# First loads and layernorm in smaller pieces, bias products moved, and 36 matmuls on ones at the start

**Trace summary.** The page is one execution under the profiler, slowest core; times in us unless marked ns, Lnnn a source line. Parts: engine busy times, 40 slices in busy tenths (PEclk is TensorE's granted clock), DMA queues, the critical chain, the costliest instruction groups (busy, mean ns, idle before and its releaser), DMA issues.

```text
span 406.8 us, 7945 instructions
## 1 busy us (share of the span) xinstructions
PE 380.4 (94%) x2273; PEld 329.4 (81%) x2273; DVE 300.1 (74%) x726; ACT 177.9 (44%) x312; POOL 278.0 (68%) x316
## 2 busy tenths in 40 slices
PE   1999989989999999999999999999999999999980
PEld 1788869878898898998987877788888888888870
DVE  4777867979578898786887787777766676676761
ACT  1385494545536535555356346643232233333310
POOL 4643867995485965957758670798997742676775
PEclk9899999999999999999999999999999999999996
DMA  6970659859589697697695995877775722322254
GB/s 216 294 281 27 209 164 383 249 202 290 175 305 282 190 335 241 221 301 231 217 300 166 402 353 201 293 266 267 274 271 170 271 81 67 91 89 70 70 155 148
DMA packets 54006, 89.65 MB, mean 220 GB/s; under 512 B 4130, under 2 KB 34274, under 8 KB 52940
## 3 DMA queue, kind: packets, MB, share of 16 engines
q1 hardware_dynamic: 43432, 75.64, 56.1%
q10 hardware_dynamic: 8420, 7.72, 5.9%
q0 software_dynamic: 2112, 5.77, 4.6%
HBM read 56.24 MB, written 32.88 MB: 219 GB/s over the span
## 4 chain that ended last, share of the span: by engine, by line
PE 80%; DVE 8%; issue 4%; POOL 3%; DMA 2%; ACT 1%; POOLq 0%; ACTq 0%; DVEq 0%
PE ps L1323 29%; PE ps L1013 29%; PE ps L1217 6%; PE ps L1219 3%; PE ps L1366 3%; PE ps L1165 3%; DVE acc L1447 2%; PE ps L1298 2%; PE ps L1067 1%; DMA x<-in_x 1%; DMA expert_out<-ysum 1%; PE ps L1175 1%; DVE stats L1406 1%; DVE probs L1604 1%; PE ps L1073 1%
## 5 line engine op out<-in xcount | busy, mean ns | idle before, releaser
L603 POOL TENSOR_TENSOR lo<-raw,hi 128x512 fp32r<-128x512 f32 x60 | 78.4, 1338 | 53.1 <-DVE acc L1447 48.7
L1323 PE MATMUL ps<-weights,bT_hi 128*128 (+1 forms) x232 | 72.4, 393 | 0.0
L1013 PE MATMUL ps<-hi,w1T_lo 128*128 128x512 f32 x128 | 52.5, 410 | 1.1 <-DVE w1T_lo L1388 1.0
L1013 PE MATMUL ps<-hi,w1T_hi 128*128 128x512 f32 x128 | 50.3, 393 | 0.0
L1323 PEld LDWEIGHTS ps<-weights,bT_hi 128*128 128x128 f32 x232 | 43.8, 189 | 7.5
L1013 PE MATMUL ps<-lo,w1T_hi 128*128 128x512 f32 x128 | 49.9, 390 | 0.0
L1323 PE MATMUL ps<-weights,bT_lo 128*128 (+1 forms) x116 | 48.4, 417 | 0.8 <-issue 0.8
L1217 PE MATMUL ps<-v,pT_hi 128*128 128x256 f32 (+3 forms) x242 | 44.9, 287 | 0.7 <-DVE pT_lo L1388 0.7
L1447 DVE SCALAR_TENSOR_TENSOR acc<-raw,b1T,acc 128x512 f32<-128x512 f32 x48 | 42.0, 875 | 1.5
L1323 PE MATMUL ps<-weights,gT_hi 128*128 (+1 forms) x232 | 42.6, 281 | 0.0
L745 ACT ACTIVATE bT_hi<-ps 128x256 fp32r<-128x256 f32 x29 | 11.1, 384 | 67.5 <-PE ps L1298 50.2
(11 more groups left out here) (227 smaller groups left out, 964.9 us busy)
## 6 DMA issues: line engine op xcount, KB each, us to landing
expert_rows<-zeros SPq DMA_DIRECT2D x11, 1024.0 KB, 10.3
raw<-in_L_ffn_wg SPq DMA_DIRECT2D x8, 1024.0 KB, 6.6
raw<-in_L_ffn_wv SPq DMA_DIRECT2D x8, 1024.0 KB, 7.1
products<-ring SPq DMA_DIRECT2D x28, 256.0 KB, 6.2
landed<-products SPq DMA_DIRECT2D x7, 1024.0 KB, 7.9
adj_sb<-in_adj SPq DMA_DIRECT2D x10, 677.0 KB
bias<-biases SPq DMA_DIRECT2D x8, 640.0 KB, 5.7
w1raw<-in_L_ffn_w SPq DMA_DIRECT2D x8, 512.0 KB, 5.3
```

The lines of the kernel that those rows point to most:

```text
L603: G.tensor_tensor(lo[j % RAWS][:, k, :], raw[j % RAWS][:, k, :], r32(hi[j % HIS][:, k, :]), ALU.subtract).then_inc(m_lo, 1)
L1013: last = nc.tensor.matmul(o, a, b, start=begins and n == 0, stop=ends and n == len(m) - 1)
L1323: last = nc.tensor.matmul(o, stationary[i][:, k, :], part(e, ats[j] + k * width, width), start=n == 0, stop=n == len(m) - 1)
```

**Old kernel.**

| | before |
|---|---|
| median of 3 runs (lowest to highest) | 413.25 us (411.39 to 414.8) |
| the profiled execution's own time, and its span | 408.56 us, 406.8 us |
| TensorE matmul busy | 380.4 us (94%) |
| VectorE busy | 300.1 us (74%) |
| GpSimd busy | 278.0 us (68%) |
| ScalarE busy | 177.9 us (44%) |
| mean granted TensorE clock | 0.987 of full speed |

**Reference program.**

```python
xn = layernorm(x)
q, k, v = xn @ Wq.T + bq, xn @ Wk.T + bk, xn @ Wv.T + bv
a = q @ k.T / sqrt(256) + adj + adj
x = x + softmax(a) @ v
xf = layernorm(x)
probs = softmax(xf @ router_w + router_b)            # top 2 of 8
h = einsum('td,edh->teh', xf, w1) + b1
gated = silu(h @ wg + bg) * (h @ wv + bv)
x = x + sum over the two chosen experts of gate * (gated @ w2 + b2)
```

**Modification.** All of it acts in the beginning.

- Loads: x comes in four pieces (two, two, four, three tiles), Wq is issued from SyncE's queue behind the first two, and the two biases come ahead of Wv and Wk. SyncE no longer waits for Wq and Wk before it issues w1 and the first expert matrix.
- Layernorm: the Newton steps are done for four tiles at a time, the first group on VectorE in ten operations where there were fourteen for eight tiles, the others on GpSimd. The statistics of the second and third group come behind the value rows of tiles 0 and 2. GpSimd takes tiles 0, 2 and 3 and all later ones, ScalarE takes tile 1.
- TensorE: 36 matmuls of a 128 x 128 bf16 tile of ones with itself into a bank that nothing uses then, ahead of everything else; the bias transpose ahead of Wv's; the bias products straight behind Wq's product, ahead of the first transposes of x; the transposes of tiles 4 and 5 between the two halves of the first query product.
- ScalarE copies the turned biases (VectorE did), and the copy of Wq's product comes behind tile 0's value rows.

```diff
-    FIRST = 2
-
-    FACTORS = [(0, 2 * PER), (2 * PER, TILES - 2 * PER)]
+    LOADS = [(0, PER // 2), (PER // 2, PER - PER // 2)] + GROUPS[1:]
...
         def factors_of(g):
-            t0, n = FACTORS[g]
+            t0, n = GROUPS[g]
             return [mv[:, t0:t0 + n, 0], mv[:, t0:t0 + n, 1]] + [rs[:, i, t0:t0 + n] for i in range(4)]
 
-        def finish_factors(wait_ge, engine, g, queue):
-
-            mean, _, var, y, tmp, shift = factors_of(g)
-            count = 14 * g
-
-            def step(ins):
-                nonlocal count
-                count += 1
-                ins.then_inc(newton1, 1)
-                wait_ge(newton1, count)
...
-            queue.sem_inc(factors_done)
+        ROWS_SCALED = 9
+
+        def scaled(g):
+            return ROWS_SCALED + 1 + 12 * g if g else ROWS_SCALED
+
+        def rows_ready(wait_ge, t):
+            if t == 1:
+                wait_ge(xn_done, 1)
+            else:
+                wait_ge(xn_last_done, max(t, 1))
...
-            for g, (t0, n) in enumerate(GROUPS):
+            def load_x(i):
+                t0, n = LOADS[i]
                 whole = n if t0 + n < TILES else n - 1
                 sp.dma_start(x1[:, t0:t0 + whole, :],
                              x[t0 * P:(t0 + whole) * P, :].rearrange("(t p) d -> p t d", p=P)
-                             ).then_inc(x_in[g], 16)
+                             ).then_inc(x_in[i], 16)
+
+            load_x(0)
+            load_x(1)
+            sp.dma_start(wq_raw[:, :, :], Wq.rearrange("(k p) d -> p k d", p=P)).then_inc(wqk_in, 16)
+            load_x(2)
+            load_x(3)
             sp.dma_start(x1[:LAST, TILES - 1, :], x[(TILES - 1) * P:N, :]).then_inc(x_in[-1], 16)
             sp.dma_start(b1rows[:, :], b1.rearrange("e (k p) -> (e k) p", p=P)).then_inc(b1_in, 16)
 
-            sp.wait_ge(wqk_in, 32)
             load_w1(0)
...
             def x_rows(t):
                 w = width(t)
-                G.tensor_scalar(xn2_all[:w, t, :], x1[:w, t, :], rs[:w, 1, t:t + 1], rs[:w, 3, t:t + 1],
-                                ALU.mult, ALU.add).then_inc(xn_last_done, 1)
+                G.tensor_scalar(xn2_all[:w, t, :], x1[:w, t, :], mv[:w, t, 0:1], rs[:w, 1, t:t + 1],
+                                ALU.subtract, ALU.mult).then_inc(xn_last_done, 1)
+
+            def group_rows(g):
+                _, _, half, y, tmp, _ = factors_of(g)
+                count = scaled(g - 1) if g > 1 else ROWS_SCALED + 1
+
+                def step(ins):
+                    nonlocal count
+                    count += 1
+                    ins.then_inc(newton1, 1)
+                    pool.wait_ge(newton1, count)
+                pool.wait_ge(rough1, 2 * g + 2)
+                for _ in range(3):
+                    step(G.tensor_tensor(tmp, y, half, ALU.mult))
+                    step(G.tensor_tensor(tmp, tmp, y, ALU.mult))
+                    step(G.tensor_scalar(tmp, tmp, 1.5, None, ALU.add))
+                    step(G.tensor_tensor(y, tmp, y, ALU.mult))
+                t0, n = GROUPS[g]
+                for t in range(t0, t0 + n):
+                    x_rows(t)
 
             pool.wait_ge(consts, 15)
-            pool.wait_ge(factors_done, 1)
-            for t in range(FIRST, 2 * PER):
+            pool.wait_ge(cleared, 7)
+            G.tensor_tensor(bqk_each[:, :], bqk[:, 0, :], wk_raw[:, :, D], ALU.mult).then_inc(bqk_mult, 1)
+            pool.wait_ge(newton1, scaled(0))
+            for t in (0, *range(2, PER)):
                 x_rows(t)
-            finish_factors(pool.wait_ge, G, 1, pool)
-            pool.wait_ge(factors_done, 2)
-            for t in range(2 * PER, TILES):
-                x_rows(t)
+            group_rows(1)
+            group_rows(2)
...
-            act.dma_start(wv_raw[:, :, :], Wv.rearrange("(k p) d -> p k d", p=P)).then_inc(wv_in, 16)
             act.dma_start(bias_rows[0:KD, :], bk.rearrange("(k p) -> k p", p=P)).then_inc(bq_in, 16)
             act.dma_start(bias_rows[KD:2 * KD, :], bq.rearrange("(k p) -> k p", p=P)).then_inc(bq_in, 16)
+            act.dma_start(wv_raw[:, :, :], Wv.rearrange("(k p) d -> p k d", p=P)).then_inc(wv_in, 16)
             act.dma_start(wk_raw[:, :, 0:D], Wk.rearrange("(k p) d -> p k d", p=P)).then_inc(wqk_in, 16)
-            act.dma_start(wq_raw[:, :, :], Wq.rearrange("(k p) d -> p k d", p=P)).then_inc(wqk_in, 16)
...
+            act.wait_ge(small_mm, 1)
+            copy(wk_raw[:, :, D], ps[:, 7, 128:128 + KD]).then_inc(cleared, 1)
+            copy(bqk[:, 0, :], ps[:, 7, 128 + KD:128 + 2 * KD]).then_inc(cleared, 1)
             act.wait_ge(wvT_mm, 1)
             copy(wvT[0][:, :, 0:D], by_k(ps[:, 5, :], KD)).then_inc(wvT_hi, 1)
             load_first_row(0)
-            for t in range(FIRST):
-                x_rows(t)
-            act.wait_ge(small_done, 1)
-            copy(wvT[0][:, :, D:VW], bk_turned[:, :, :]).then_inc(wvT_hi, 1)
-            act.wait_ge(wqk_mm, 1)
-            copy(wqk[0][:, :, :], ps[:, 4:7:2, 0:D]).then_inc(wqk_hi, 1)
+            x_rows(1)
             x_hi(0)
             x_hi(1)
             for t in range(TILES):
-                if t + 2 < TILES:
+                if t + 2 < PER or PER <= t < TILES - 2:
                     x_hi(t + 2)
                 v_part(t)
+                if t == 0:
+                    act.wait_ge(wvT_lo, 3)
+                    copy(wqk[0][:, :, :], ps[:, 4:7:2, 0:D]).then_inc(wqk_hi, 1)
+                if t == PER - 1:
+                    x_hi(PER)
+                    x_hi(PER + 1)
...
+            pe.wait_ge(zeros_set, 3)
+            for _ in range(36):
+                nc.tensor.matmul(ps[:, 3, 0:P], ones[:, :], ones[:, :], start=True, stop=True)
             pe.wait_ge(consts, 6)
+            TURNED_ROWS = 128
+            pe.wait_ge(bq_in, 32)
+            nc.tensor.transpose(ps[:, 7, TURNED_ROWS:TURNED_ROWS + 2 * KD], bias_rows[:, :], ident[:2 * KD, :2 * KD]
+                                ).then_inc(small_mm, 1)
             pe.wait_ge(wv_in, 16)
             for k in range(KD):
                 for m in range(KD):
                     last = nc.tensor.transpose(ps[:, 5, k * D + m * P:k * D + (m + 1) * P],
                                                wv_raw[:, m, k * P:(k + 1) * P], ident[:, :])
             last.then_inc(wvT_mm, 1)
-            TURNED_ROWS = 128
-            pe.wait_ge(bq_in, 32)
-            nc.tensor.transpose(ps[:, 7, TURNED_ROWS:TURNED_ROWS + 2 * KD], bias_rows[:, :], ident[:2 * KD, :2 * KD]
-                                ).then_inc(small_mm, 1)
             pe.wait_ge(wqk_in, 32)
             pe.wait_ge(cleared, 7)
...
+            turn_biases()
             transpose_x(0)
             transpose_x(1)
-            turn_biases()
             for t in range(TILES):
-                if t + 2 < TILES:
+                if t + 2 < PER or PER <= t < TILES - 2:
                     transpose_x(t + 2)
                 value_rows(t)
                 if t == 0:
                     pe.wait_ge(b1_in, 16)
-                    pe.wait_ge(small_done, 3)
+                    pe.wait_ge(small_done, 2)
                     nc.tensor.transpose(ps[:, 7, 0:E * KH], b1rows[:, :], ident[:E * KH, :E * KH]).then_inc(b1T_mm, 1)
                 if t == 2:
+                    pe.wait_ge(wqk_lo, 1)
                     turn_w1(0, 0, 5)
-                    pe.wait_ge(wqk_lo, 1)
                     turn_w1(0, 1, 4)
                 if t == 3:
-                    queries(0)
+                    queries(0, range(1))
+                    transpose_x(PER)
+                    transpose_x(PER + 1)
+                    queries(0, range(1, KD))
...
+            def statistics(i):
+                t0, n = LOADS[i]
+                dve.wait_ge(x_in[i], 16 if t0 + n < TILES else 32)
                 for t in range(t0, t0 + n):
                     V.bn_stats(stats[:width(t), t, :], x1[:width(t), t, :]).then_inc(stat_done, 1)
+
+            def rough_factors(g):
+                t0, n = GROUPS[g]
                 dve.wait_ge(mv_done, t0 + 1)
                 for t in range(t0, t0 + n):
                     dve.wait_ge(stat_done, t + 1)
                     V.bn_aggr(mv[:width(t), t, :], stats[:width(t), t, :]).then_inc(mv_done, 1)
                 dve.wait_ge(mv_done, t0 + n + 1)
-
-            def rough_factors(g):
                 _, var, half, y, _, _ = factors_of(g)
-                V.tensor_scalar(half, var, EPS, None, ALU.add).then_inc(rough1, 1)
+                V.tensor_scalar(half, var, EPS, -0.5, ALU.add, ALU.mult).then_inc(rough1, 1)
                 dve.wait_ge(rough1, 2 * g + 1)
-                rough_rsqrt(y, half).then_inc(rough1, 1)
+                V.tensor_scalar(y.bitcast(I32), half.bitcast(I32), -0.5, HALF_MAGIC, ALU.mult, ALU.add
+                                ).then_inc(rough1, 1)
+
+            def finish_first():
+                mean, _, half, y, tmp, shift = factors_of(0)
+                dve.wait_ge(rough1, 2)
+                for i in range(3):
```

(73 more changed lines are left out.)

**Outcome.** Run time went up by 1.4%.

The changed kernel takes 418.04 us (median of 4 runs, 412.82 to 418.79), the kernel before 412.32 us (4 runs beside them). The ratio is 1.0143, with a 95% interval of 1.0073 to 1.0213: it became slower by 1.4%. The profiled execution took 417.39 us, its span is 415.6 us against 406.8 us.

A forecast was written before the change was run, and what follows sets the result against it. The prediction took TensorE, with 80% of the chain that ended last, to bound the whole kernel. The first value product 3.4 us earlier, less 0.6 us given back, left 2.8 us: 413.25 - 2.8 = 410.4 us, range 407.4 to 413.0 us.

The forecast's parts named there:

- A shift of the first value product reaches the end: Whole kernel: starting the first value product earlier shortens the time nearly whole, if TensorE keeps its order; 3.4 us before deductions.
- The layernorm's factors at about 9.5 us: Beginning, layernorm: with four tiles' statistics and ten steps first, factors come at about 9.5 us, the first row at 10 us.
- TensorE's own strand to the first value product: Beginning, TensorE: Wq lands near 7 us; its product, bias products, transposes and high and low part end at 13.7 us, 3.4 us earlier.
- Given back: 0.6 us: Tiles 3 and 4: VectorE's statistics and Wq's low part, and GpSimd's twelve Newton steps, cost 0.6 us, so 2.8 us stay.
- The 36 multiplications counted for nothing: Start, TensorE: they run while it would idle until 5.30 us; a clock effect under 1 us is possible, counted as nothing.
- The way to the other side: Tiles 3 and 4: statistics and slower GpSimd factors stall TensorE, its clock drops, 414.5 us; slower by over 1% had 0.07.

**Why the prediction was wrong.**

The forecast was 410.4 us, faster by 2.8 us, with a range to 413.0 us. Measured were 418.04 us against 412.32 us.

**Main cause.** The change puts the statistics of tiles 4 to 7 on VectorE behind the value rows of tile 0. GpSimd can't begin their Newton steps before 20.50 us (after 9.13 us of idling), so TensorE waits for GpSimd's rows before tiles 4, 5 and 8, 4.59 us in all. Behind the first two of these waits its clock is at the lower level again, which costs about another 1.3 us (an estimate: six products of the query took 2.70 us there and 1.40 us at full clock). With these statistics alone put back ahead of Wq's product the ratio to the kernel before fell from 1.0143 to 1.0037, and the first softmax came at 49.78 us instead of 56.87 us (49.43 us in the kernel before); 1.8 us of that are an earlier first value product, the other 5.3 us fall between it and the softmax.

**A shift of the first value product reaches the end, since TensorE holds 80% of the chain.** This failed in its condition, "if TensorE then keeps its order", which is not enough. TensorE does keep its order, and that is why it stands still whenever a row is late. The product came 1.36 us earlier, where 3.4 us were forecast, and the first softmax 7.4 us later. That lag of 7.4 us was carried unchanged to 256 us, so the carrying itself held, for the loss.

**The layernorm's factors at about 9.5 us.** They came at 7.80 us; the strand was not the one that decides, as said.

**TensorE's own strand to the first value product: 7 + 3.8 + 1.5 + 1.4 = 13.7 us.** The profiled execution had 15.76 us. The last of the two weights landed at 8.57 us, not 7, and the bias products ran at the lower clock (1.85 us for the second set instead of 1.03 us). In two variants with the same beginning, in which Wq's product started at 7.47 and 7.88 us and the bias products ran at full clock (1.03 us), the value product began at 13.38 and 13.96 us, 5.9 and 6.1 us behind the start of Wq's product where the forecast had 6.7 us. So the steps were sized about right; the landing was put too early, and it and the clock vary by execution.

**Given back: 0.6 us.** This is the term that failed. It knew that VectorE's statistics and GpSimd's Newton steps stand ahead of tiles 3 and 4, but gave them 0.6 us. Measured were 8.8 us: from the first value product to the first softmax the changed kernel took 41.11 us and the kernel before 32.31 us. TensorE idled for 6.28 us of it (4.59 us for GpSimd's rows), against 0.30 us. The term left out three things:

- The third group (tiles 8 to 10). Its Newton steps follow the second group's rows on GpSimd and its statistics come behind tile 2; the largest single wait (2.82 us) was for tile 8.
- The row's form. Subtract and multiply takes 1.22 us a row, multiply and add 0.54 us; the forecast used the old row's time. With the old form alone the row was 0.54 us again, but the kernel took 414.01 us at a ratio of 1.0145 (1.0068 to 1.0222), which doesn't tell its price. Beside the early statistics it moved the ratio from 1.0037 to 1.0016, inside the intervals. So a price of the form is not shown.
- GpSimd's backlog. In the kernel before GpSimd does the first two chunks of a weight matrix in a row and waits 0.71 and 0.62 us for VectorE's accumulations before the third and the fourth, and the accumulations of that stage take 0.74 to 1.22 us. Late, GpSimd finds all four ready, runs them without a pause, and one accumulation takes 7.09 us. With the statistics early it took 4.94 us, with the old rows as well 4.00 us. In the profiled execution of the changed kernel TensorE idled 0.99 us around it; how much of the time hangs on it alone was not tried.

**The 36 multiplications counted for nothing.** This held for the time. Without them the changed kernel took 416.93 us (ratio 1.0188), and added to the kernel before they gave 1.0014 (0.9972 to 1.0056). The clock of 0.50 from 10 to 19.6 us looked like a rival cause and is at most a small part: without them the clock was at its upper level when the bias products ran (1.03 us for the second set instead of 1.85 us), and the kernel was no faster. That execution got its weights 1.10 us later and needed 6.11 us instead of 7.19 us from there to the first value product, so the lower clock cost about 1.1 us ahead of it. Whether the multiplications brought it on isn't shown: in the four other kernels with them the same bias products took 1.03 us.

**The way to the other side: stalls at tiles 3 and 4, the clock lost, 414.5 us.** It named the mechanism, at tile 4 if not at tile 3, and the clock was lost there too: it was back at its lower level from about 26.5 to 29.9 us, behind the waits for tiles 4 and 5. But it gave slower by over 1% a chance of 0.07, and it didn't see tile 8.

**Still open.** With the second group's statistics early and GpSimd's rows in the old form the kernel is level with the one before (1.0016, 0.998 to 1.0052) and not the 0.7% faster that was forecast. TensorE still waits 1.40 us before tile 8 and VectorE is held for 4.00 us, and from the first value product to the first softmax it takes 33.50 us against 32.31 us, which leaves 0.6 us of the lead at the softmax; where the rest goes by 256 us was not found. It is open too why the changed kernel's runs lie apart (412.82 us once, 417.39 to 418.79 us three times).

**What to carry to other kernels.**

Before moving work behind a step of the bottleneck engine, follow it through all its consumers to the last group: a helper engine with a serial chain (here twelve small operations and then rows) needs its input far ahead. TensorE won 1.4 us at its first value product and lost far more to a helper whose row for tile 4 had been ready 8 us ahead (14.2 us, transposed at 22.5 us) and was then late. When an operation is rewritten to save another, read its new duration on that engine; here two small operations saved per group cost 0.68 us in every row.

**What the runs showed of the hardware that was not expected.**

- On GpSimd, a row of 128x256 with subtract and multiply takes 1.22 us, with multiply and add 0.54 us. The two also take their per-row operands from different places (the first from the tile of means and the tile of factors, the second both from the tile of factors), and the runs don't separate the two.
- An accumulation on VectorE with two operands in SBUF took 7.09 us instead of 0.74 us while GpSimd ran four subtractions and a fifth one (36.93 to 43.23 us) without a gap. It ended 0.55 us after the last of them. In the five variants of the changed kernel one accumulation took 6.25, 5.43, 4.94, 4.00 and 3.97 us beside five or three such operations in a row, and it too ended 0.55 us after the last. The Trainium skill, SBUF — State Buffer, section "SBUF: two separate sides", says that such an operation of VectorE and one of GpSimd that reads SBUF exclude each other, and that the one which starts first keeps the shared ports for its whole instruction. The trace agrees that VectorE is blocked and not slowed, but not on who is served: VectorE's operation is recorded as starting 0.24 us before the first subtraction (0.58 us in the variant with the early statistics alone), while GpSimd's last row still ran, and it came through only after all of them. It doesn't hold for GpSimd's rows either, which also read SBUF: beside one of them the accumulation took its usual time.

```profile
27.98 0.74 DVE L1479 SCALAR_TENSOR_TENSOR acc<-raw,b1T,first_row 128x512 f32<-128x512 f32 x1
```

- The granted clock of the same beginning differs by execution: it was at 0.50 (the lower level, 1.2 GHz) from 10 us to nearly 20 us in the changed kernel, read full to 13 us in two variants that begin alike, and was at 0.50 from 10 to 12 us in a third. In the changed kernel a gap of 1.72 us before Wq's product stood ahead of the fall. The 36 multiplications neither kept it up (in the kernel before with them it fell just before 8 us) nor, taken away, brought a gain in time. The Trainium skill, TensorE: Matmul & The Clock Gate, section "What's actually happening", says that activity releases the throttle, which is the idea of such multiplications. The durations agree in part: behind the multiplications Wv's four transposes took 0.63 to 0.66 us in three kernels, but 1.11 and 1.12 us in two, and 1.08 to 1.11 us in the three without them. What follows them is idle again, and Wq's product in the kernel before took 3.81 us with and without them.
- The granted clock reads 1.00 from the start of every one of these traces, also where TensorE has done nothing yet, and until its first recorded change it doesn't tell the speed: Wv's four transposes took 1.08 us in the kernel before and 0.66 us in the changed one, and the clock read 1.00 in both.
